# Attention probabilities times values: one full-precision product replaced by three rounded passes

## The edit

The values are taken out of their banks as two rounded parts, as keys are. ScalarE makes two exponentials of each chunk: one rounded, into memory, and one at full precision in place over the scores. VectorE subtracts the first from the second and so makes the remaining part, and signals `p_lo`. TensorE does three rounded passes for each tile of 128 keys. The scores of chunk k wait for `p_lo` of chunk k - 2 rather than for its exponential. ScalarE no longer rounds wq and wo: GpSimd does both steps of their split. The rings of prob and wq go from 4 to 3, buffers are placed anew, and two loads of feed-forward weights get other positions.

```diff
-RING, LAG = 4, 2
+RING, LAG = 3, 2
-WQ_RING = 4
+WQ_RING = 3
-HAS_HI = ("k", "kx", "q", "x")
+HAS_HI = ("k", "kx", "v", "vx", "q", "x")
-WF_LOAD = [max(DONE_AT[m] + 4, NCH // B + LAG + 1 if m < 3 else HALF_KEYS + 2 if m == 3 else NCH if m < AHEAD else
+KEYS_USED = {3: NCH // B + 2 * KC, 4: NCH - 2 * KC}
+WF_LOAD = [max(DONE_AT[m] + 4, NCH // B + LAG + 1 if m < 3 else KEYS_USED.get(m, NCH - 2) + 2 if m < AHEAD else
...
-        prob = sb(att, "prob", [P, RING, 2, 512], F32)
+        prob = sb(att, "prob", [P, RING, 2, 2, 512], F32R)
...
     def scores(k):
-                    pe.wait_ge(exp_done, k - 1)
+                    pe.wait_ge(p_lo, k - 1)
...
     def values(k):
-                pe.wait_ge(exp_done, k + 1)
+                pe.wait_ge(p_lo, k + 1)
                 for a in range(2):
                     t = 2 * c + a
-                    mm = pe.matmul(bank[0:HD + 1, 6, :], v[b][:, t, g, :], prob[:, k % RING, a, :], start=t == 0,
-                                   stop=t == KT - 1)
+                    hi, lo = [prob[:, k % RING, part, a, :] for part in range(2)]
+                    pe.matmul(bank[0:HD + 1, 6, :], v[b][0][:, t, g, :], hi, start=t == 0, stop=False)
+                    pe.matmul(bank[0:HD, 6, :], v[b][1][:, t, g, :], hi, start=False, stop=False)
+                    mm = pe.matmul(bank[0:HD + 1, 6, :], v[b][0][:, t, g, :], lo, start=False, stop=t == KT - 1)
...
     # ScalarE, chunk k
-                    act.activation(prob[:, k % RING], bank[:, bass.ts(k % 2, 2), :], ACT.Exp, scale=SCALE
-                                   ).then_inc(exp_done, 1)
+                    scored = bank[:, bass.ts(k % 2, 2), :]
+                    act.activation(prob[:, k % RING, 0], scored, ACT.Exp, scale=SCALE)
+                    act.activation(scored, scored, ACT.Exp, scale=SCALE).then_inc(exp_done, 1)
...
-                for q in range(OC + 1, NQ):
-                    if k == WQ_HI[q]:
-                        round_wq(q)
-                for n in range(GROUPS):
-                    if k == WO_HI[n]:
-                        round_wo(n)
...
     # VectorE
+            def rest_of_prob(k):
+                dve.wait_ge(exp_done, k + 1)
+                dve.tensor_tensor(prob[:, k % RING, 1], bank[:, bass.ts(k % 2, 2), :], f32(prob[:, k % RING, 0]),
+                                  ALU.subtract).then_inc(p_lo, 1)
...
     # VectorE, first at each position k, ahead of the maximum
+                if 0 <= k - 1 < NCH:
+                    rest_of_prob(k - 1)
...
     # GpSimd
+            def split_wq(q):
+                at = q % WQ_RING
+                pool.wait_ge(wq_in[at], 16 * (q // WQ_RING + 1))
+                pool.tensor_copy(wq[:, at, 0], wq_raw[:, at, 1]).then_inc(wq_hi, 1)
                 pool.wait_ge(wq_hi, q + 1)
-                pool.tensor_tensor(wq[:, q % WQ_RING, 1], wq_raw[:, q % WQ_RING, 1], f32(wq[:, q % WQ_RING, 0]),
-                                   ALU.subtract).then_inc(wq_lo, 1)
+                pool.tensor_tensor(wq[:, at, 1], wq_raw[:, at, 1], f32(wq[:, at, 0]), ALU.subtract).then_inc(wq_lo, 1)
```

More of the change, by code:

```diff
@@ L107 @@
 CLOSE = dict(zip(LATE, (NCH, NCH, NCH + 2)))
-WQ_HI, WQ_LO = [[max(Q_AT[q] - lead, 0) if q in Q_AT else None for q in range(NQ)] for lead in (4, 3)]
+WQ_SPLIT = [max(Q_AT[q] - 3, 0) if q in Q_AT else None for q in range(NQ)]
 def at_block(k, lead):
@@ L145 @@
 MADE, DONE_AT = dequant_places()
-HALF_KEYS = NCH - NCH // B // 2
-WF_LOAD = [max(DONE_AT[m] + 4, NCH // B + LAG + 1 if m < 3 else HALF_KEYS + 2 if m == 3 else NCH if m < AHEAD else
+KEYS_USED = {3: NCH // B + 2 * KC, 4: NCH - 2 * KC}
+WF_LOAD = [max(DONE_AT[m] + 4, NCH // B + LAG + 1 if m < 3 else KEYS_USED.get(m, NCH - 2) + 2 if m < AHEAD else
                NCH + LAST_OF[m - AHEAD] + 2)
@@ L157 @@
 WO_LOAD = [2] + [WO_AT[n - 1] + BR for n in range(1, GROUPS - 2)] + [WO_AT[GROUPS - 4] + BR + 1, WO_AT[GROUPS - 3] + BR]
-WO_HI = [at + 2 for at in WO_LOAD]
-WO_LO = [at + 3 for at in WO_LOAD]
-WO_HI[0], WO_LO[0] = 6, 7
+WO_SPLIT = [at + 3 for at in WO_LOAD]
+WO_SPLIT[0] = 7
 def flamingo_block(nc, x, ctx_t, wkv_t, wq_t, wo_t, codes, absmax, g_xattn, g_ffn, weights, sums, out):
@@ L203, in flamingo_block @@
         wq = sb(fixed, "wq", [P, WQ_RING, 2, DC, P], F32R)
+        sg = sb(raw, "sg", [P, 2, ROWS], F32)
+        hid = sb(raw, "hid", [P, ROWS], F32)
+        hT = [sb(raw, f"hT_{s}", [P, 2, ROWS], F32R) for s in ("hi", "lo")]
+        raw.close()
         qT = [sb(fixed, f"qT_{s}", [HD + 1, 2 * G, SEQ], F32R) for s in ("hi", "lo")]
@@ L212, in flamingo_block @@
             kT[b] = [kT_parts[:, :, part, :] for part in range(2)]
-            v[b] = sb(att_kv, f"v_{b}", [P, KT, KV, HD + 1], F32)
-            if b == 0:
-                sb(att_kv, "gap", [P, (3 * 2 * FW - KV * (2 * KEYS + KT * (HD + 1)))], F32)
+            v[b] = [sb(att_kv, f"v_{s}_{b}", [P, KT, KV, n], F32R) for s, n in (("hi", HD + 1), ("lo", HD))]
         raw = ExitStack()
@@ L223, in flamingo_block @@
         early.close()
-        prob = sb(att, "prob", [P, RING, 2, 512], F32)
+        prob = sb(att, "prob", [P, RING, 2, 2, 512], F32R)
         oS = sb(att, "oS", [HD + 1, 2, 512], F32)
         rB = sb(att, "rB", [HD, 2, 512], F32)
-        oP = sb(att, "oP", [P, OC, SEQ], F32)
+        raw = ExitStack()
+        oT_raw = sb(raw, "oT_raw", [P, 2, 2, OC, SEQ], F32)
+        raw.close()
         oT = sb(att, "oT", [P, 2, 2, OC, SEQ], F32R)
@@ L234, in flamingo_block @@
         wo_places = [(wo_late, wo_late_raw) if n == GROUPS - 2 else (wo, wo_raw) for n in range(GROUPS)]
-        sg = sb(att, "sg", [P, 2, ROWS], F32)
-        hid = sb(att, "hid", [P, ROWS], F32)
-        hT = [sb(att, f"hT_{s}", [P, 2, ROWS], F32R) for s in ("hi", "lo")]
         att.close()
@@ L268, in flamingo_block @@
         mx_done, max_done, st_done, exp_done = sem("mx_done"), sem("max_done"), sem("st_done"), sem("exp_done")
+        p_lo = sem("p_lo")
         pv_done, o_copied, rden_done, o_normed = sem("pv_done"), sem("o_copied"), sem("rden_done"), sem("o_normed")
@@ L295, in places @@
         def places(kind, i, o):
+            if kind in ("v", "vx"):
+                return [(o[:, 0:KV * HD].rearrange("p (h d) -> p h d", h=KV), value_places(kind, i))]
             if kind in ("x", "x2"):
@@ L298, in places, with value_places @@
             return query_places(o, i) if kind == "q" else key_places(o, kind, i)
-        def value_place(kind, t):
+        def value_places(kind, t):
             b, tile = divmod(t, CT) if kind == "v" else divmod(t, XT)
-            return v[b][:, tile if kind == "v" else CT + tile, :, 0:HD]
+            return [part[:, tile if kind == "v" else CT + tile, :, 0:HD] for part in v[b]]
         def queries(n, t, rows):
@@ L382, in load_wf @@
                 on.wait_ge(pv_done, NCH // B)
-            elif m == 3:
-                on.wait_ge(st_done, HALF_KEYS)
+            elif m in KEYS_USED:
+                on.wait_ge(st_done, KEYS_USED[m])
             elif m < AHEAD:
-                on.wait_ge(pv_done if m >= 5 else st_done, NCH)
+                on.wait_ge(pv_done, NCH)
             else:
@@ L610, in gate_up @@
                     if t == 0 and part:
-                        pe.wait_ge(exp_done, NCH - 1)
+                        pe.wait_ge(p_lo, NCH - 1)
                     for c in range(DC):
@@ L620, in down @@
                 if t == 0:
-                    pe.wait_ge(exp_done, NCH)
+                    pe.wait_ge(p_lo, NCH)
                 for r in range(BR * batches[0], BR * (batches[-1] + 1)):
@@ L682, in lead_chunk @@
                     act.copy(dst[:, 0], part).then_inc(split_hi, 1)
[L684 to L691, removed]
             def round_wf(m):
@@ L722, in _ @@
                     ins.then_inc(unit_hi, 1)
-                if kind == "v" and i >= CT:
-                    round_wq(i - CT)
                 bend_steps(("unit", u))
@@ L785, in take_out @@
             def take_out(kind, i, o):
-                if kind in ("v", "vx"):
-                    return dve.tensor_copy(value_place(kind, i), o[:, 0:KV * HD].rearrange("p (h d) -> p h d", h=KV))
                 for src, dst in places(kind, i, o):
@@ L924, in _ @@
             for b in range(B):
-                pool.memset(v[b][:, :, :, HD:HD + 1], 1.0).then_inc(ones_done, 1)
+                pool.memset(f32(v[b][0][:, :, :, HD:HD + 1]), 1.0).then_inc(ones_done, 1)
             pool.wait_ge(zero_done, 2)
@@ L955, in normalize_output @@
                 o, r = (t[0:HD, n % 2, :].rearrange("p (h s) -> p h s", h=2) for t in (oS, rB))
+                to = oT_raw[:, group % 2, 1]
                 if n % 2 == 0:
-                    if group:
-                        pool.wait_ge(o_lo, group)
-                    pool.tensor_tensor(oP[0:HD, 0:2, :], o, r, ALU.mult).then_inc(o_normed, 1)
+                    if group >= 2:
+                        pool.wait_ge(item_done, ITEM["wo", BR * (group - 2) + BR - 1] + 1)
```

(38 more changed lines are left out.)

## The program it belongs to

```python
def attention(latents, context, Wq, Wk, Wv, Wo):
    hidden = concatenate([context, latents], axis=1)        # 768 keys
    q = (latents @ Wq.T).reshape(b, 256, 16, 96)
    k = (hidden @ Wk.T).reshape(b, 768, 4, 96)
    v = (hidden @ Wv.T).reshape(b, 768, 4, 96)
    scores = einsum('bkgqd,bksd->bkgqs', q, k) / sqrt(96)
    attn = softmax(scores, axis=-1)
    out = einsum('bkgqs,bksd->bkgqd', attn, v)
    return out.reshape(b, 256, 1536) @ Wo.T

x = x + tanh(g_xattn[0]) * attention(layernorm(x), ctx, Wq, Wk, Wv, Wo)
h = silu(layernorm(x) @ dequant(gate).T) * (layernorm(x) @ dequant(up).T)
x = x + tanh(g_ffn[0]) * (h @ dequant(down).T)
```

## The kernel as it stood

| | before |
|---|---|
| median of 3 runs | 440.89 us |
| profiled execution | 440.63 us, span 438.8 us, granted clock 0.992 |
| TensorE (PE) busy | 420.1 us, 96% |
| ScalarE (ACT) busy | 283.0 us, 64% |
| VectorE (DVE) busy | 249.0 us, 57% |
| GpSimd (POOL) busy | 173.7 us, 40% |

### Its profile

The page is one execution under the profiler, slowest core; times in us unless marked ns, Lnnn a source line. Parts: engine busy times, 40 slices in busy tenths (PEclk is TensorE's granted clock), DMA queues, the critical chain, the costliest instruction groups (busy, mean ns, idle before and its releaser), DMA issues.

```text
span 438.8 us, 5352 instructions
## 1 busy us (share of the span) xinstructions
PE 420.1 (96%) x2008; PEld 331.6 (76%) x2008; DVE 249.0 (57%) x397; ACT 283.0 (64%) x275; POOL 173.7 (40%) x118
## 2 busy tenths in 40 slices
PE   5999799999999999999999799999998999999996
PEld 4999679766777777777777577666886898888884
DVE  3988367646464473564557946632479335964314
ACT  5366976297865756837757447699464589988210
POOL 5012123055743944926628608359452020330300
PEclk9999999999999999999999999999999999999999
DMA  8960100685365454468652615646546087400002
GB/s 279 332 203 2 49 0 26 236 246 136 83 200 122 155 164 139 145 138 286 200 127 92 206 27 163 216 102 224 105 148 212 13 320 247 142 3 0 0 1 96
DMA packets 24042, 61.27 MB, mean 140 GB/s; under 512 B 9296, under 2 KB 9552, under 8 KB 24016
## 3 DMA queue, kind: packets, MB, share of 16 engines
q1 hardware_dynamic: 24016, 60.93, 46.2%
HBM read 51.12 MB, written 9.73 MB: 139 GB/s over the span
## 4 chain that ended last, share of the span: by engine, by line
PE 78%; DVE 9%; DMA 7%; ACT 4%; issue 1%; SPq 0%
PE bank L594 16%; PE bank L482 15%; PE bank L484 14%; PE bank L483 14%; PE bank L560 5%; PE bank L580 5%; PE bank L576 5%; PE bank L577 5%; DMA wf_raw<-ffn_weights 2%; ACT code_in L710 2%; DVE wf L800 2%; DMA softmax_sums<-rden 1%; DMA wq_raw<-in_wq_t 1%; DMA den<-oS 1%; DVE negmax L831 1%
## 5 line engine op out<-in xcount | busy, mean ns | idle before, releaser
L710 ACT ACTIVATE code_in<-code_in 128x1536 f32<-128x1536 f32 (+1 forms) x112 | 166.2, 1485 | 1.3
L734 ACT ACTIVATE prob<-bank 128x1024 f32<-128x1024 f32 x48 | 48.9, 1019 | 64.8 <-PE bank L580 64.8
L594 PE MATMUL bank<-prob,v 128*97 128x512 f32 x192 | 89.9, 592 | 0.0
L831 DVE TENSOR_REDUCE negmax<-bank 128x1 fp32r<-128x768 f32 x64 | 61.1, 955 | 39.7 <-PE bank L560 39.3
L948 POOL TENSOR_TENSOR scale_in<-code_in,scale_in 128x1536 f32<-128x1536 f32 x11 | 38.5, 3502 | 80.0 <-ACT code_in L710 79.9
L482 PE MATMUL bank<-xT_hi,wf 128*128 128x256 f32 (+1 forms) x160 | 52.8, 330 | 1.0 <-issue 0.6
L560 PEld LDWEIGHTS bank<-kT,qT_hi 96*128 96x128 f32 x128 | 37.0, 313 | 21.0 <-DVE negmax L831 10.2
L484 PE MATMUL bank<-xT_hi,wf 128*128 128x256 f32 (+1 forms) x160 | 52.2, 326 | 0.0
L483 PE MATMUL bank<-xT_lo,wf 128*128 128x256 f32 (+1 forms) x160 | 52.1, 326 | 0.0
L560 PE MATMUL bank<-kT,qT_hi 96*128 96x512 f32 (+1 forms) x128 | 45.9, 441 | 6.2 <-DVE negmax L831 3.9
L594 PEld LDWEIGHTS bank<-prob,v 128*97 128x97 f32 x192 | 29.8, 163 | 27.9 <-issue 26.6
(11 more groups left out here) (104 smaller groups left out, 860.9 us busy)
## 6 DMA issues: line engine op xcount, KB each, us to landing
code_in<-in_codes SPq DMA_DIRECT2D x14, 768.0 KB, 5.7
scale_in<-in_absmax SPq DMA_DIRECT2D x28, 384.0 KB, 6.7
ffn_weights<-scale_in SPq DMA_DIRECT2D x11, 768.0 KB, 4.4
wf_raw<-ffn_weights SPq DMA_DIRECT2D x11, 768.0 KB, 7.1
wq_raw<-in_wq_t SPq DMA_DIRECT2D x24, 256.0 KB, 5.4
wo_raw<-in_wo_t SPq DMA_DIRECT2D x7, 768.0 KB, 5.4
rB<-softmax_sums SPq DMA_DIRECT2D x16, 192.0 KB, 3.7
ctx_raw<-in_ctx_t SPq DMA_DIRECT2D x8, 256.0 KB, 6.7
```

The costliest lines, as they stand in the source:

```text
L594: mm = pe.matmul(bank[0:HD + 1, 6, :], v[b][:, t, g, :], prob[:, k % RING, a, :], start=t == 0, stop=t == KT - 1)
L710: act.activation(src.bitcast(F32), src if j == 0 else src.bitcast(F32), ACT.Prelu, bias=bias, scale=scale, alpha=alpha).then_inc(bent, 1)
L734: act.activation(prob[:, k % RING], bank[:, bass.ts(k % 2, 2), :], ACT.Exp, scale=SCALE).then_inc(exp_done, 1)
L831: dve.tensor_reduce(negmax[:, n % 2, t:t + 1], bank[:, 4:6, :].rearrange("p a n -> p (a n)")[:, 0:KEYS], AX.X, ALU.max, negate=True).then_ ...
```

## On the chip

Slower: a run takes 1.5% more time than it did.

The changed kernel takes 447.75 us, the median of 4 runs (446.34 to 448.05), against 441.25 us before on the same measurement. The ratio is 1.0146, with a 95% interval of 1.0124 to 1.0168: slower by 6.5 us, outside the predicted range of 427 to 438 us.

A forecast was written before the change was run, and what follows sets the result against it. TensorE was taken to bound the kernel, 100% busy in most of the attention. From 440.9 us, 15.4 saved in value passes and 6 added (waits 4, last chunk 1, start 1) gave 431.5 us, range 427 to 438.

The forecast's parts named there:

- The passes are cheaper: Value passes on TensorE: six rounded passes replace the full-precision product, 1.40 against 1.72 us, saving 0.32 us per chunk, 15.4 us.
- All of it on TensorE's path: Claim that the whole 15.4 us saved in the value passes shortens the path of TensorE, the bounding engine.
- The slack of the bank: Scores' way to their bank's next use grows from 1.02 to 3.3 us, leaving 4.5 us slack; 4 us taken for waits.
- The load of the two helpers: ScalarE and VectorE, beside TensorE, were each expected to be near 85 to 90% busy in the attention, in program order.
- 1 us for the last chunk: Cost allowed for the last chunk of the attention, before the feed-forward part: 1 us.
- 1 us for the value units at the start: Cost allowed at the kernel's start, because the value units now need ScalarE too: 1 us.
- ScalarE as an equal partner in the danger: In the attention, ScalarE's second exponential (49 us) was counted beside VectorE's subtractions (62 us), both engines nearly full.
- GpSimd with room left: GpSimd takes over the copies of wq and wo, some 27 us, and was said to have room left.
- The way to the other side: Attention at the pace of ScalarE and VectorE: 0.45 us lost per chunk, 22 us, giving 447 us; slower had chance 0.07.

## Afterwards

### Why the prediction was wrong

The main cause of the outcome is the subtraction that makes the remaining part of the probabilities: 48 instructions of 1.22 us, 58.4 us, put into VectorE's program ahead of maxima, items and weight splits that TensorE waits for. With that subtraction alone left out (the third pass reads the rounded part instead) the kernel took 430.6 us, against 447.75 us with it and 441.25 us before. So the subtraction costs 17.2 us. Items are TensorE's query and output projections between the chunks.

Point by point:

- **The passes are cheaper.** Predicted was 0.32 us saved per chunk, 15.4 us in all. Right in size: six passes took 1.42 us where the full-precision product was put at 1.72. But with the passes alone, without second exponential and subtraction, the kernel took 432.2 us, against 441.05 us for the kernel before in the same series. That is 8.9 us less, or about 11 us if the 2 us lost at the start are added, and not 15.4.
- **"All of it on TensorE's path."** Not quite. Over a period of six chunks the kernel gained 1.29 us (30.09 to 28.80) where 6 x 0.32 = 1.92 were due, and without the subtraction still only 1.52 us. The longest position of six (7.40 us before, 7.46 after) gains nothing: there two items use one bank in turn, VectorE's two take-outs of 0.86 us lie between them, and the shorter value passes no longer cover them.
- **The slack of the bank.** The prediction followed one loop, scores, two exponentials, subtraction, next scores, and gave it 4.5 us of slack and 4 us of waits. That loop fits: scores waited 1.1 us for their bank. The failed step is this price of waits, 4 us against the 17.2 us that the subtraction costs, and its premise that only this loop matters. The load of the two helpers, put at 85 to 90% of the attention, was not the measure either: from 120 to 210 us VectorE was 78% busy and ScalarE 80%, and TensorE 99.7%. VectorE works in order, so each subtraction also delays everything behind it. TensorE's wait for maxima grew from 3.9 to 9.8 us.
- **"1 us for the last chunk."** It was a wait of 4.2 us: a weight split of 2.92 us stood ahead of the last subtraction, and after the pause TensorE ran about 4.8 us at half clock, some 2.4 us lost by my estimate (half of that stretch). Moving the last subtraction ahead of that split, and nothing else, gave 445.0 us, 2.7 us back.
- **"1 us for the value units at the start."** It was 2.2 us at the first scores. In the timeline ScalarE's rounding of values, with a dequantization step behind it, stands ahead of the rounding of the transposed latents, which starts at 41.9 us and not at 39.7; that this alone makes the 2.2 us was not tried.
- **ScalarE as an equal partner in the danger.** It wasn't. The second exponential, 49 us of work, costs nothing that can be seen: 430.6 us with it and 432.2 us without, when the subtraction is out. With the subtraction in and the second exponential out, the kernel was even slower, 456.2 us.
- **"GpSimd with room left."** The average said so (46% busy), but VectorE and GpSimd block one another. At one place VectorE stood 3.5 us in a row operation until GpSimd's subtraction ended; GpSimd itself ended 1.0 us later than before, with a copy of 1.47 us taken over. With GpSimd's roundings given back to ScalarE TensorE's wait at this place was 3.2 us, not 5.6. The kernel before had the same block, 3.40 us for an instruction on one column, and the prediction did not look for it.
- **The way to the other side.** The prediction put it at 447 us, and 447.75 us was measured, but by another way: not a steady 0.45 us per chunk. The attention gained until chunk 30, and lost 9.0 us from there to the end of the span.

By place, the kernel with the subtraction lost 17 us against the one without: 1 us in chunks 0 to 4, 1 us from there to chunk 30, 7.4 us from chunk 30 to 37 (about 1 us of it a wait for a DMA ahead of chunk 31, which the changed kernel with the last subtraction moved did not show), 3.8 us to chunk 47, and 4 us from there to the end of the span. Two waits and the clock behind them make up most of it. At the layer norm TensorE waited 5.6 us for a maximum against 1.3 us without the subtraction, at the end of the attention 4.2 us against 1.7. Behind the two waits it ran for 4.5 and 5 us at a granted clock of 0.50; without the subtraction the clock stayed at 1.00. Half of these stretches is an estimated 4.7 us, so the two places come to about 11 of the 17 us.

What stays open: how the 17 us divide between plain queueing, the longer way from scores to values and blocks by GpSimd, as they come at the same places. For the 5.6 us at the layer norm two runs give a hint: it was 4.5 us with the maximum put ahead of the subtraction, and 3.2 us with GpSimd's roundings given back to ScalarE. Both kernels were slower as a whole, 456.3 and 458.6 us, the first because scores and items waited instead (7.6 and 3.5 us), the second with ScalarE waiting 33.0 us for loads of wq. The copies on GpSimd alone are not the cause, as all of them are in the kernel of 430.6 us; what they cost beside the subtraction is known at this one place only.

### What to carry to other kernels

When work moves off the limiting engine, follow not only the data's own loop but the program of the engine that receives it: list what stands behind the new instruction and which of it the limiting engine waits for. The busy share did not tell where the trouble lay: VectorE held at 78% from 120 to 210 us and made TensorE wait between 210 and 260 us, where it was 74% busy apart from its standing beside GpSimd. So look at what the long instructions meet, not at the share alone. And look for short instructions with long records in the trace before: they mark two engines that block one another.

### What the runs showed of the hardware that was not expected

- VectorE and GpSimd block each other for whole instructions: 3.40 us for one column (before), 5.03 us for a split that takes 1.75 us elsewhere (with the second exponential left out), each ending with or 1.6 us after GpSimd's instruction. It goes the other way too: a GpSimd copy of 1.47 us took 3.00 us beside the weight split at the end of the attention. The subtraction from the bank, with only one input in the memory, was never stretched: all 48 took 1.21 to 1.23 us, also beside GpSimd. By the Trainium skill, "SBUF — State Buffer", section "Who interferes with whom", a VectorE instruction with at most one input in the memory, outside the two-port modes, does not contend; the records agree.
- Less work on ScalarE made the kernel 8.4 us slower, and in its trace two weight splits of VectorE took 4.57 and 5.03 us beside GpSimd.
- The clock fell to 0.50 after a pause of 4.2 us, and after one of 2.3 us at the same place with the last subtraction moved; with a wait of 1.7 us there (no subtraction at all) it stayed at 1.00. The kernel before showed it too, after 2.6 us near 250 us. But with the six passes alone it fell to half after a wait of only 1.35 us near 210 us, so the length of the pause does not decide by itself.
- An exponential in place over the bank takes as long as one into memory, 1,020 and 1,022 ns for 1,024 columns.
